# New instruction orders in a self-attention pipeline, and the bias add moved behind the deviations in routing

### What is the reference?

```python
x = x + cross_attention(layernorm(x), ctx)        # 16 heads over 514 keys
x = x + self_attention(layernorm(x))              # below, a = layernorm(x)
x = x + experts(layernorm(x))                     # top 8 of 16 experts and a shared one

# self-attention, 8 heads of 32, 8 "qubits" a head
Q, K, V = a @ Wq + bq, a @ Wk + bk, a @ Wv + bv
qq, kq = Q @ Wc2q + bc2q, K @ Wc2q + bc2q
fid = (qq @ kq.T) / max(norm(qq) * norm(kq), 1e-8)
qw = fid * (1 + 0.1 * sin(pi * fid))
aw = 0.5 * qw + 0.5 * (Q @ K.T) / sqrt(32)
attn = softmax(aw) @ V @ Wo + bo
x1 = layernorm(a + attn) * g1 + beta1
qm = (x1 @ W1 + b1) @ Wm + bm
ff = ((tanh(qm) * cos(qm * pi / 4)) @ Wqo + bqo) @ W2 + b2
out = layernorm(x1 + ff) * g2 + beta2

# routing of the experts, c = layernorm(x)
scores = sigmoid(c @ gate_w.T)
chosen = top_k(scores + expert_bias, 8)
combine = 2.826 * scores[chosen] / sum(scores[chosen])
```

### What was edited?

No operation is added or removed. In the self-attention loop the lists of GpSimd, TensorE, ScalarE and VectorE are put in another order. On TensorE, the four `weigh` parts and the four `plain` parts no longer alternate, the queries come ahead of the keys, and the waits stand with whichever operation now comes first; on ScalarE the attention output and the roots stand ahead of the exponential, the queries' copy ahead of the sine and the keys' behind it; on VectorE `centre` and `shift` run for pair i - 4 where they ran for pair i - 3, and the softmax sums stand behind the spread of the norms. In routing, GpSimd's `selection` (the bias) goes from the first to the last place of the step, and `keep`, `choose` and `combine` run for pair i - 3 where they ran for i - 2, with one more step at the end.

```diff
@@ -696,10 +696,11 @@
                     nc.gpsimd.tensor_tensor(x1_b[:, i % 2], x1[:, i % 2], nxt["beta2"][:], ALU.add).then_inc(s["x1_b_out"], 1)
 
                 for i in range(N2 + LAST):
+                    if in_range(i - 1):
+                        residual_shifted(i - 1)
+                        keep(i - 1)
                     if in_range(i):
                         deviation1(i)
-                        keep(i)
-                        residual_shifted(i)
                     if in_range(i - 3):
                         deviation2(i - 3)
 
@@ -748,16 +749,16 @@
                     mm.then_inc(s["a_turned"], 1)
 
                 def keys(i, m):
-                    if m == 0:
-                        pe.wait_ge(s["a_t_out"], i + 1)
                     for k in range(KT):
                         mm = nc.tensor.matmul(x1_k_ps[:, D * m:D * (m + 1)], loads["wk_self"][:, k, P * m:P * (m + 1)], a_t[:, i % 2, k, :],
                                               start=(k == 0), stop=(k == KT - 1))
                     mm.then_inc(s["k_sum"], 1)
 
                 def queries(i, m):
-                    if m == 0 and i >= 4:
-                        pe.wait_ge(s["v_t_out"], i - 3)
+                    if m == 0:
+                        pe.wait_ge(s["a_t_out"], i + 1)
+                        if i >= 4:
+                            pe.wait_ge(s["v_t_out"], i - 3)
                     for k in range(KT):
                         mm = nc.tensor.matmul(vt_q_ps[:, D * m:D * (m + 1)], loads["wq_self"][:, k, P * m:P * (m + 1)], a_t[:, i % 2, k, :],
                                               start=(k == 0), stop=(k == KT - 1))
@@ -773,8 +774,10 @@
                     mm.then_inc(s["v_sum"], 1)
 
                 def to_qubits(i, m):
-                    if m == 0 and i:
-                        pe.wait_ge(s["fid_out"], i)
+                    if m == 0:
+                        pe.wait_ge(s["qk_out"], 4 * (i + 1))
+                        if i:
+                            pe.wait_ge(s["fid_out"], i)
                     mm = nc.tensor.matmul(c_dots_ps[0:64, :], loads["w_c2q"][:, m, :], qk[:, i % 2, m].rearrange("p z n -> p (z n)"),
                                           start=(m == 0), stop=(m == KT - 1))
                     if m == KT - 1:
@@ -811,10 +814,8 @@
                 def plain(i, r):
                     if r:
                         pe.wait_ge(s["plain_sum"], 4 * i + r)
-                    else:
-                        pe.wait_ge(s["qk_out"], 4 * (i + 1))
-                        if i:
-                            pe.wait_ge(s["logit_out"], i)
+                    elif i:
+                        pe.wait_ge(s["logit_out"], i)
                     rows = slice(32 * r, 32 * r + 32)
                     for j in range(2):
                         for m in range(KT):
@@ -870,38 +871,33 @@
                     mm.then_inc(s["qm_sum"], 1)
 
                 for i in range(N2 + LAST):
-                    if i == N2 + 1:
-                        fold_back()
                     if in_range(i):
                         turn_an(i)
-                    if in_range(i - 3):
-                        weigh(i - 3, 0)
                     if in_range(i - 1):
-                        plain(i - 1, 0)
                         to_qubits(i - 1, 0)
                         to_qubits(i - 1, 1)
                     if in_range(i - 3):
-                        weigh(i - 3, 1)
-                    if in_range(i - 1):
-                        plain(i - 1, 1)
+                        weigh(i - 3, 0)
                     if in_range(i):
                         attend(i, 0)
-                    if in_range(i - 1):
-                        norms(i - 1)
+                    if in_range(i - 3):
+                        weigh(i - 3, 1)
+                        weigh(i - 3, 2)
+                        weigh(i - 3, 3)
                     if in_range(i):
                         attend(i, 1)
+                    if i == N2 + 1:
+                        fold_back()
+                    if in_range(i - 1):
+                        plain(i - 1, 0)
+                        norms(i - 1)
                     if in_range(i - 3):
-                        weigh(i - 3, 2)
+                        output(i - 3)
                     if in_range(i - 1):
-                        plain(i - 1, 2)
-                    if in_range(i - 3):
-                        weigh(i - 3, 3)
+                        dots(i - 1, 0)
+                        plain(i - 1, 1)
                     if in_range(i - 4):
                         turn_v1(i - 4)
-                    if in_range(i - 1):
-                        dots(i - 1, 0)
-                    if in_range(i - 3):
-                        output(i - 3)
                     if in_range(i - 1):
                         dots(i - 1, 1)
                     if i == 0:
@@ -912,17 +908,17 @@
                     if in_range(i):
                         turn_a(i)
                     if in_range(i - 1):
+                        plain(i - 1, 2)
+                        plain(i - 1, 3)
                         spread_norms(i - 1)
+                    if in_range(i):
+                        queries(i, 0)
+                        queries(i, 1)
+                        keys(i, 0)
+                        keys(i, 1)
                     if in_range(i - 4):
                         qubits(i - 4)
                     if in_range(i):
-                        keys(i, 0)
-                        keys(i, 1)
-                    if in_range(i - 1):
-                        plain(i - 1, 3)
-                    if in_range(i):
-                        queries(i, 0)
-                        queries(i, 1)
                         values(i)
 
             @block.scalar
@@ -941,14 +937,14 @@
 
                 def keys_out(i):
                     act.wait_ge(s["k_sum"], 2 * (i + 1))
-                    if i >= 2:
-                        act.wait_ge(s["plain_sum"], 4 * (i - 1))
                     for m in range(KT):
                         nc.scalar.activation(qk[:, i % 2, m, 1, :], x1_k_ps[:, D * m:D * (m + 1)], ACT.Identity,
                                              bias=loads["b_qk"][:, KT + m:KT + m + 1]).then_inc(s["qk_out"], 1)
 
                 def queries_out(i):
                     act.wait_ge(s["q_sum"], 2 * (i + 1))
+                    if i >= 2:
+                        act.wait_ge(s["plain_sum"], 4 * (i - 1))
                     for m in range(KT):
                         nc.scalar.activation(qk[:, i % 2, m, 0, :], vt_q_ps[:, D * m:D * (m + 1)], ACT.Identity,
                                              bias=loads["b_qk"][:, m:m + 1]).then_inc(s["qk_out"], 1)
@@ -1013,21 +1009,22 @@
                     if in_range(i - 1):
                         qubits_out(i - 1)
                         squares_out(i - 1)
+                    if in_range(i - 3):
+                        att_out(i - 3)
+                    if in_range(i - 1):
+                        roots(i - 1)
                     if in_range(i - 2):
                         exp(i - 2)
-                    if in_range(i - 1):
-                        roots(i - 1)
-                    if in_range(i - 3):
-                        att_out(i - 3)
+                    if in_range(i):
+                        a_out(i)
                     if in_range(i - 4):
                         v1_out(i - 4)
                     if in_range(i):
-                        a_out(i)
-                        keys_out(i)
+                        queries_out(i)
                     if in_range(i - 1):
                         curve(i - 1)
                     if in_range(i):
-                        queries_out(i)
+                        keys_out(i)
 
             @block.vector
             def _(dve):
@@ -1183,37 +1180,41 @@
                         finish(i - 2)
                         maxima(i - 2)
                         lessen(i - 2)
+                    if in_range(i - 4):
+                        centre(i - 4)
                     if in_range(i - 1):
                         spread_keys(i - 1)
-                        norms_out(i - 1)
                     if in_range(i):
                         residual(i)
                         statistics(i)
+                    if in_range(i - 1):
+                        norms_out(i - 1)
+                    if in_range(i - 4):
+                        shift(i - 4)
+                    if in_range(i):
+                        normalise(i)
+                    if i == 1:
+                        fold_out()
+                    if in_range(i - 1):
+                        inverse_norms(i - 1)
+                        spread_out(i - 1)
+                    if in_range(i - 3):
+                        residual2(i - 3)
                     if in_range(i - 2):
                         totals(i - 2)
                         probabilities(i - 2)
-                    if in_range(i):
-                        normalise(i)
```

(33 more changed lines are left out.)

### What does the profiler show before the change?

One profiled execution on the slowest core, in us unless ns is written; L12 is line 12 of the kernel. 1 busy time (PEld: TensorE's weight loads), 2 busy tenths in 40 slices (PEclk: granted clock), 3 DMA queues, 4 the chain that ended last, 5 costly groups with the idle time before them and its releaser, 6 DMA issues.

```text
span 2130.5 us, 40727 instructions
## 1 busy us (share of the span) xinstructions
PE 1961.6 (92%) x15662; PEld 1503.8 (71%) x15712; DVE 1287.7 (60%) x3127; ACT 785.7 (37%) x1382; POOL 333.6 (16%) x617
## 2 busy tenths in 40 slices
PE   5899988889999986668999999999999999999998
PEld 3444444366666664447888888888888888888887
DVE  4777777726767675774555555555555555555554
ACT  2666666625554542332222222222222222222222
POOL 4555555211212111330000000000000000000000
PEclk9999999979999995558999999999999999999999
DMA  5455455110101001100000000000000000000002
GB/s 168 146 151 155 139 158 149 27 39 22 32 22 32 22 12 55 35 20 16 16 16 16 16 1 16 16 16 16 1 16 16 16 1 16 16 16 1 1 11 70
DMA packets 67951, 90.74 MB, mean 43 GB/s; under 512 B 10288, under 2 KB 44208, under 8 KB 67504
## 3 DMA queue, kind: packets, MB, share of 16 engines
q1 hardware_dynamic: 46256, 50.25, 8.1%
q10 hardware_dynamic: 21504, 37.88, 5.5%
HBM read 73.00 MB, written 14.73 MB: 41 GB/s over the span
## 4 chain that ended last, share of the span: by engine, by line
PE 54%; issue 0%; DVE 0%; DVEq 0%
PE y_ps L1633 18%; PE gate_ps L1618 18%; PE up_ps L1618 18%; DVE q_all L1700 0%; DVEq L1591 0%
## 5 line engine op out<-in xcount | busy, mean ns | idle before, releaser
L1658 ACT ACTIVATE silu<-gate_ps 128x512 f32<-128x512 f32 x272 | 162.7, 598 | 844.0 <-PE gate_ps L1618 844.0
L1684 DVE TENSOR_TENSOR h<-up_ps,silu 128x512 f32<-128x512 f32 x272 | 188.1, 692 | 452.7 <-PE up_ps L1618 452.7
L1633 PE MATMUL y_ps<-w_hi,h_hi 128*128 128x256 f32 x1088 | 307.6, 283 | 1.6 <-issue 1.6
L1633 PE MATMUL y_ps<-w_lo,h_hi 128*128 128x256 f32 x1088 | 307.4, 283 | 0.0
L1633 PE MATMUL y_ps<-w_hi,h_lo 128*128 128x256 f32 x1088 | 307.4, 282 | 0.0
L1700 DVE SCALAR_TENSOR_TENSOR q_all<-y_ps,comb_all,q_all 128x256 f32<-128x256 f32 x544 | 237.8, 479 | 73.0 <-PE y_ps L1633 72.2
L490 DVE TENSOR_REDUCE top<-s_ps 128x1 f32<-128x257 f32 x512 | 196.8, 415 | 85.9 <-PE s_ps L240 85.3
L1633 PEld LDWEIGHTS y_ps<-w_hi,h_hi 128*128 128x128 f32 x1088 | 207.7, 191 | 7.7 <-issue 1.8
L1633 PEld LDWEIGHTS y_ps<-w_lo,h_hi 128*128 128x128 f32 x1088 | 207.4, 191 | 6.7
L1633 PEld LDWEIGHTS y_ps<-w_hi,h_lo 128*128 128x128 f32 x1088 | 208.1, 191 | 0.0
L359 ACT ACTIVATE probs<-t_ps 128x512 f32<-128x512 f32 x256 | 153.3, 603 | 91.9 <-PE t_ps L249 56.5
(11 more groups left out here) (216 smaller groups left out, 3090.5 us busy)
## 6 DMA issues: line engine op xcount, KB each, us to landing
ctx_sb<-in_ctx_t ACTq DMA_DIRECT2D x32, 1028.0 KB, 6.6
raw<-in_experts SPq DMA_DIRECT2D x17, 768.0 KB, 4.2
parts_scratch<-kv_parts SPq DMA_DIRECT2D x96, 64.5 KB
k_stack<-parts_scratch SPq DMA_DIRECT2D x64, 96.8 KB
x_sb<-in_x ACTq DMA_DIRECT2D x32, 128.0 KB, 3.0
x_c<-in_x SPq DMA_DIRECT2D x16, 256.0 KB, 2.8
x_scratch<-x_b SPq DMA_DIRECT2D x16, 256.0 KB, 2.2
x_f<-x_scratch SPq DMA_DIRECT2D x16, 256.0 KB, 2.7
```

The lines of the kernel that those rows point to most:

```text
L1633: mm = nc.tensor.matmul(y_ps[j % 2][:, c, :], hp[:, 2 * (j % 2) + half, P * c:P * (c + 1)], wp[:, e % 2, 2, half, :], start=(i == 0), stop ...
L1658: nc.scalar.activation(silu[:, u % 2], gate_ps[u % 2][:], ACT.Silu).then_inc(s["silu_out"], 1)
L1684: nc.vector.tensor_tensor(h[:, u % 2], up_ps[u % 2][:], silu[:, u % 2], ALU.mult).then_inc(s["h_out"], 1)
```

### What were the times without the change?

| what | value |
|---|---|
| time before, median of 3 | 2127.76 us (2125.51 to 2131.55) |
| the profiled execution | 2132.29 us, span 2130.5 us |
| mean granted TensorE clock of the span | 0.943 |
| busy share of the span: PE, DVE, ACT, POOL | 92%, 60%, 37%, 16% |
| self-attention, 680 to 720 us: busy PE, DVE, ACT, POOL | 37.65, 29.93, 19.86, 9.57 us of 40; clock 1.00 |
| self-attention: VectorE's `bounded` of the first and last pair | 473.3 and 796.3 us |
| self-attention: start of the keys' copies of two pairs in sequence | 690.49 and 711.72 us |
| routing, 920 to 960 us: busy PE, DVE, ACT, POOL | 24.79, 29.50, 12.75, 14.90 us of 40; clock 0.50 |

### Did it help?

Change in run time: -1.5%.

The changed kernel takes 2094.16 us (2093.53 to 2097.53) against 2126.67 us before, taken again beside it: a ratio of 0.9846, 95% interval 0.9827 to 0.9865, 33 us faster.

The account below looks back on a forecast made before the run. The prediction took TensorE to set self-attention's pace and a closed loop through GpSimd's bias add and deviations to bound routing; 2127.8 - 3 (self-attention) - 20 (routing) = 2105 us, range 2090 to 2121.

Parts of the forecast that it names:

- the larger of its two terms: Routing: with the bias last the closed loop opens and TensorE's own order binds, 20 us saved after added drain.
- the smaller one: Self-attention: removed TensorE waits less the cost of separated small blocks, net 0.2 us a step over 16 steps, 3 us saved.
- removed waits: Self-attention on TensorE: waits for the spread and before the first weighing vanish, with small change about 1.1 us a step.
- small blocks: Self-attention on TensorE: weighings and plain products taken apart cost 0.2 us for each of four or five, 0.9 us a step.
- the spread's wait: Self-attention on TensorE: 0.77 us a step idle for the norms' spread, expected gone with two plain products ahead of it.
- The strongest way to the other side: Self-attention: blocks standing alone cost 32 us net against 20 from routing, giving 2140 us; chance of slower 0.06.

### Why was the prediction right, and where it was wrong?

The forecast was 2105 us, 23 us less than before; the kernel became 33 us faster, ratio 0.9846, and took 2094.16 us. The main cause is routing: with the routing change alone it was 22.7 us faster (ratio 0.9893), with the self-attention orders alone 12.5 us (0.9941). The forecast came this near because the larger of its two terms was sized right; the smaller one was a quarter of what was measured.

**Routing, 20 us forecast, 22.7 measured: right in size.** The forecast was that the bias add, waiting 4.96 us for the scores ahead of the deviations, closed a loop of 8.10 us, and that TensorE's own list of 6.63 us would bind once it opened. The step became 6.56 us, with the turning starting where the feed ends. One step of the argument was too simple: it gave the bias's place the whole credit. With the bias moved last and the choice left at pair i - 2, the step fell only to 7.79 us and the ratio to 0.9975, because the bias then waits behind GpSimd's deviations, VectorE's choice waits 1.61 us for the bias, and VectorE's next statistics feed the next deviations: a second loop, hidden beneath the first by 0.3 us. With the choice moved later and the bias left first, the ratio was 0.9999. Each half removes one of two loops of nearly equal length; only both give the 23 us.

**Self-attention, 3 us forecast, 12.5 measured: the mis-sized term.** The forecast set 1.1 us a step of removed waits against 0.9 us of small blocks (weighings and plain products of 0.45 us) that lose the block they overlapped with, 0.2 us net. The step went from 21.23 to 20.25 us, 0.98 net, 15.7 us in 16 steps; the interval of the ratio allows 9 to 16 us. By the starts of neighbouring blocks in the two traces, the price of taking the small blocks apart was 0.74 us (3.48 against 2.74 us for the eight weighings and plain products, each reckoned to the next block's start). The gain was 1.73 us: 0.33 ahead of the first weighing, 0.84 at the spread, and, not in the forecast, 0.29 by which the block behind the spread's product starts sooner, and 0.27 over the queries, keys, qubit product and values, which now follow one another in another order. No run separates the new orders of the four engines' lists.

**Why the spread's wait went: the forecast named the wrong reason.** It said that two plain products ahead of the spread would hide the wait. With the spread put back ahead of them, the step stayed 20.25 us with no wait. What changed is when VectorE has made the spread and when TensorE comes for it. Counted from VectorE's residual add behind the second `attend` (`x`, from 701.64 us before and 662.45 after), the spread ended 5.89 us later before and 4.94 us later after, and TensorE's last block ahead of it in the old order, the turning of `a`, ended 5.17 and 5.86 us later. So the spread was 0.72 us too late and is now 0.92 us early. On VectorE's side 0.91 us are the operation's own length, 1.60 us before and 0.69 after; taking the softmax sums away from ahead of it gave next to nothing on top, since another operation (`q_all`) and a wait of 0.59 us for GpSimd's deviations came into that stretch. On TensorE's side 0.69 us are its list: the norms and two plain products now stand between the second `attend` and that turning, where two weighings and one plain product stood. Before, the spread ran while GpSimd added two full tiles (`a_bo` from 705.71 for 1.26 us and `x1_b` from 706.93 for 1.73); after, these adds run beside VectorE's `sine`, which grew from 0.69 to 1.69 us in turn, at a place where nobody waits for it. The traces agree with the page "SBUF — State Buffer" of the Trainium skill, section "SBUF: two separate sides", by which, of a VectorE operation with two SBUF inputs and a GpSimd operation that reads SBUF, the one that starts first keeps a shared pair of ports for its whole length and the other waits. Here the spread started 0.22 us behind `a_bo` and ended 0.56 us behind its end. These shares are read from the traces; no run separated them.

**The strongest way to the other side** was that the blocks that stand alone would cost 2 us a step more than the waits give back. They cost 0.74, and putting them back in turn on the changed kernel made it slower, 2121.43 us, by the clock and not by the blocks: the full-speed step shrank to 19.71 us, but TensorE ran into idle gaps of up to 2.3 us in the packed run of small blocks, the granted clock fell to 0.50 (1.2 GHz) behind them, and steps of 21 to 27 us followed. So the order that looks worse block by block holds the clock. Alternation alone does not cost the clock: the kernel before alternated too, but with at most three small blocks in a row where this one had five, and its clock was 0.98 from 520 to 735 us against 0.84. The forecast had this neither as a gain nor as a risk.

**What stays open.** Why TensorE stops in the packed run: every engine is idle, the profile shows nothing that is waited for, and the gap lies inside one block. That the small instructions are used up faster than they are supplied would fit, but no run tests it. What makes the clock fall is open as well: gaps of like length cost it nothing in the kernel before (below). And the clock's falls near the ends of the self-attention stage differ between executions of the same code (that stage took 376.6 and 361.7 us in two traces), so the stage's gain is better read from the repeated times than from one pair of profiles.

### What carries over to other kernels?

When a wait closes a loop, ask what loop is the next longest before crediting one edit: here two loops of 8.1 and 7.8 us lay over each other, and opening either alone gave 0.0 to 0.25%. Judge a reordering by the step it leaves and by the granted clock of the stage, not by the block distances alone: the tighter packing had the shorter full-speed step and the slower kernel. An operation whose mean time is over twice that of its equals is worth a look at what ran beside it; here GpSimd's adds went to where they stretch an operation that no engine is seen to wait for.

### What did the hardware show that was not expected?

- A step holds 288 small matmuls (8 blocks of 32 and two of 16) and as many weight loads. With weighings 1 to 3 and plain products 1 and 2 packed together TensorE idled 0.3 to 2.3 us in mid-block with no wait that the profile shows, and each of the nine falls of the clock between 540 and 790 us followed such a gap.
- The clock falls behind such a gap: idle from 633.96 to 636.23 us, granted clock 0.77 in the next window and 0.50 from 638 us, back at 1.00 from 644 us. The page "TensorE: Matmul & The Clock Gate" of the Trainium skill, Part 1, says that the gate goes by how busy TensorE has recently been; this gap agrees with it in kind.
- Such a gap is neither enough nor needed. In the kernel before TensorE stood still 0.77 us for the spread in every step, and the granted clock stayed at 1.00 through five of these waits between 680 and 785 us; in the changed kernel the clock fell at 744 us with TensorE 4.80 us busy in the window from 740 to 745.
- Two of VectorE's operations with two inputs in SBUF, the spread and `sine`, took 1.60 and 1.69 us instead of 0.69 where GpSimd's adds ran beside them.
